# Host-side layout and 8-bit decoding of FFN weights, moved into the next group, in a Mamba block with a quantised FFN

## The chip, the cores and the metric

The kernel runs on one core of a Trainium2 chip. The metric is the device time of one execution in microseconds. The engines are PE (matrix products), DVE and POOL (elementwise), ACT (functions and copies) and SP (here it only issues DMAs). Each engine works through its own list of instructions in order, and waits on semaphores that the other engines raise.

## The reference

The input u has 16 sequences of 256 tokens with 256 channels, in fp32. Two residual blocks follow each other, both with a layer norm behind the sum:

```
x = layernorm(u + mamba(u))
x = layernorm(x + ffn(x))

mamba: zxbcdt = u @ W_in                       # 256 -> 512 (z) + 768 (x, B, C) + 8 (dt)
       xBC = silu(causal conv, 4 taps, of xBC) ; dt = softplus(dt + dt_bias) ; A = -exp(A_log)
       y = ssd(x * dt, A * dt, B, C) + x * D   # scan over the tokens, 8 heads of 64, state 128
       y = y * silu(z) ; y = y * rsqrt(mean(y^2) + eps) * norm_scale ; return y @ W_out
ffn:   gate, up: 256 -> 2048 ; inter = gelu_tanh(gate) * up ; down: 2048 -> 256
       weight = NVFP4_LUT[4-bit code] * scale  # two codes per packed int32, one scale per 32 of K
```

The packed words arrive as int32, of which only the low byte carries two 4-bit codes. The three FFN matrices have 1,572,864 weights together.

## The kernel before, in words

The 4096 tokens are worked through in 8 groups of 512. For each group there is a mixer part (projections, convolution, scan, output projection, first norm) and an FFN part (16 units of 128 hidden channels, second norm). Every fp32 product is made of three products of split operands (a high part "hi" rounded for PE and a low part "lo", the difference): `mm3` in lines 372 to 377.

The order of the work is written out by hand. `SLOTS` (line 31) lists the steps of the mixer in 17 slots: the projections x4, x5, x0..x3 and z0..z3, then the scan of four token tiles t (XT, R, D, Y and so on), then gT, op (output projection), ln1 and ln2. `run` (line 248) walks through the slots of group g and puts one FFN unit of group g-1 behind each slot, so that PE has the units' products while the mixer's chain waits. Behind the slots stand the last `down` products, `uT` of group g+1 (u transposed by PE, then split), F1 (h transposed and split for the FFN), the end of the FFN, and dt and x4 of group g+1. Group 0 has no FFN beside it. There the same places, up to the slot with op0, hold the decoding of the FFN weights, in 12 pieces (`prep`). Groups 1 to 6 are a hardware loop, group 7 is written out, and `run_end` does the last FFN alone.

A piece of `prep` goes round the engines: SP loads 256 KB of words (line 312), DVE turns them into 16-bit floats with six operations (lines 920 to 933), POOL multiplies by the scales into fp32 (line 1030), PE transposes the result (line 546), ACT copies out the high part (line 674), PE subtracts it (line 551) and ACT copies out the low part. F1 of group 0 waits for all twelve. Two of the pieces, and the start of a third, stand ahead of the first x4 on DVE.

In the scan POOL builds R (`R_hi`, `R_lo`, line 1003, in the buffers of uT), which PE needs for D; ACT takes exponentials of D (line 632, tile dec); DVE weights dec (line 823); PE forms Y from it (line 461). DVE's taps of the convolution are line 782, its FFN product is line 896, its low part of the FFN's inner values (in_lo) is line 883.

## Time and profile before

| | |
|---|---|
| three timed runs | 998.45, 999.83, 1000.14 us; median 999.83 |
| span of the profiled execution | 996.1 us, from its first to its last instruction |
| busy PE / DVE / ACT / POOL | 94% / 72% / 45% / 23% of the span |
| mean granted clock of PE | 0.970 |
| moved by DMA | 18.17 MB, mean 18 GB/s |

The device time of the profiled execution itself is not recorded, only its span; it is 3.7 us below the median of the timed runs. A busy PE is a share of time in which some product was in flight, not a share of its peak. The busy digits of the page are tenths of 40 equal slices of 24.9 us.

### The profile page before, as it was taken

What the parts mean: (1) busy time and instruction counts of PE and PEld (TensorE: products, weight loads), DVE (VectorE), ACT (ScalarE), POOL (GpSimd) and SP (SyncE); (2) the same over time, 40 slices, a digit from 0 to 9 for tenths busy, and PEclk for the clock granted to TensorE, in tenths of its full rate; (3) what the DMA queues carried; (4) which work ended last, traced back from release to release, by engine and by line L of the source; (5) the groups of instructions that cost most, each with busy time, mean ns of one, the idle gap of its engine ahead of it and who ended that gap; (6) DMA issues with size and microseconds to landing.
All of it is one profiled execution on the core that took longest, in us unless ns stands there. A gap on an engine that the chain in (4) does not pass through costs nothing.

```text
span 996.1 us, 15844 instructions
## 1 busy us (share of the span) xinstructions
PE 932.5 (94%) x5433; PEld 813.2 (82%) x5433; DVE 721.5 (72%) x1294; ACT 446.3 (45%) x739; POOL 229.2 (23%) x231
## 2 busy tenths in 40 slices
PE   5867879999999999999999999999999999999996
PEld 4655768799888888799888888799888888798885
DVE  6899768676977588666977598666977588676433
ACT  3543344363545444452545454453545444362321
POOL 3247401331034011331034011331034011331000
PEclk8977999999999999999999999999999999999999
DMA  5010010000100010000100010000100010000100
GB/s 157 22 33 21 1 43 1 1 2 22 42 0 0 0 63 0 0 0 21 42 0 0 0 63 0 0 0 21 42 0 0 0 64 1 1 1 1 43 1 21
DMA packets 16036, 18.17 MB, mean 18 GB/s; under 512 B 3430, under 2 KB 14216, under 8 KB 16008
## 3 DMA queue, kind: packets, MB, share of 16 engines
q1 hardware_dynamic: 16008, 17.80, 5.4%
q8 instruction: 17, 0.28, 0.1%
q14 instruction: 11, 0.09, 0.0%
HBM read 9.41 MB, written 4.19 MB: 14 GB/s over the span
## 4 chain that ended last, share of the span: by engine, by line
PE 81%; DVE 12%; issue 2%; ACT 2%; DMA 1%; POOL 1%; SPq 0%; ACTq 0%; POOLq 0%; DVEq 0%
PE mixer L461 6%; PE gate_bank L375 6%; PE gate_bank L377 5%; PE gate_bank L376 5%; PE down L375 5%; PE up_bank L375 5%; PE down L377 5%; PE down L376 5%; PE up_bank L376 5%; PE up_bank L377 5%; PE mixer L375 5%; PE mixer L377 5%; PE mixer L376 5%; DVE dec L823 5%; PE mixer L443 2%
## 5 line engine op out<-in xcount | busy, mean ns | idle before, releaser
L375 PE MATMUL down<-wd_hi,in_hi 128*128 128x256 f32 x512 | 145.3, 284 | 0.1
L377 PE MATMUL down<-wd_hi,in_lo 128*128 128x256 f32 x512 | 144.4, 282 | 0.0
L376 PE MATMUL down<-wd_lo,in_hi 128*128 128x256 f32 x512 | 144.2, 282 | 0.0
L1003 POOL TENSOR_TENSOR uT_hi<-tri,dA_hi 128x1024 fp32r<-128x1024 f32 x32 | 63.6, 1986 | 329.5 <-DVE dA_lo L761 215.7
L782 DVE SCALAR_TENSOR_TENSOR xbc<-mixer,chan,xbc 128x510 f32<-128x510 f32 x144 | 107.3, 745 | 25.3 <-ACT xbc L594 22.9
L650 ACT ACTIVATE in_hi<-act_sb 128x512 fp32r<-128x512 f32 x128 | 80.4, 628 | 91.4 <-PE down L377 63.8
L663 ACT ACTIVATE act_sb<-gate_bank 128x512 f32<-128x512 f32 x128 | 76.4, 597 | 100.1 <-PE gate_bank L377 94.8
L896 DVE TENSOR_TENSOR act_sb<-up_bank,act_sb 128x512 f32<-128x512 f32 x128 | 87.8, 686 | 36.6 <-PE up_bank L377 31.2
L375 PE MATMUL gate_bank<-hT_hi,wg_hi 128*128 128x512 f32 x256 | 109.3, 427 | 0.1
L883 DVE TENSOR_TENSOR in_lo<-act_sb,in_hi 128x512 fp32r<-128x512 f32 x128 | 94.5, 739 | 20.2 <-ACT in_hi L650 20.2
L823 DVE TENSOR_TENSOR dec<-dec,cb 128x1024 f32<-128x1024 f32 x32 | 75.2, 2351 | 43.6 <-ACT dec L632 43.1
L377 PE MATMUL gate_bank<-hT_hi,wg_lo 128*128 128x512 f32 x256 | 102.8, 402 | 0.0
L376 PE MATMUL gate_bank<-hT_lo,wg_hi 128*128 128x512 f32 x256 | 102.4, 400 | 0.0
L375 PE MATMUL up_bank<-hT_hi,wu_hi 128*128 128x512 f32 x256 | 101.5, 397 | 0.0
L376 PE MATMUL up_bank<-hT_lo,wu_hi 128*128 128x512 f32 x256 | 100.9, 394 | 0.0
L375 PEld LDWEIGHTS down<-wd_hi,in_hi 128*128 128x128 f32 x512 | 96.6, 189 | 5.3 <-DVE in_lo L883 0.3
L377 PE MATMUL up_bank<-hT_hi,wu_lo 128*128 128x512 f32 x256 | 100.8, 394 | 0.0
L376 PEld LDWEIGHTS down<-wd_lo,in_hi 128*128 128x128 f32 x512 | 96.4, 188 | 4.9
L377 PEld LDWEIGHTS down<-wd_hi,in_lo 128*128 128x128 f32 x512 | 96.4, 188 | 0.0
L594 ACT ACTIVATE xbc<-mixer,chan 128x512 f32<-128x512 f32 x48 | 37.4, 779 | 101.8 <-PE mixer L377 101.8
L461 PE MATMUL mixer<-xdt,dec 128*128 128x64 f32 x512 | 64.3, 281 | 19.8 <-DVE dec L823 19.8
L461 PEld LDWEIGHTS mixer<-xdt,dec 128*128 128x128 f32 x512 | 61.8, 197 | 23.2 <-issue 23.2
(183 smaller groups left out, 2011.2 us busy)
## 6 DMA issues: line engine op xcount, KB each, us to landing
u_sb<-in_L_attn_u_dram SPq DMA_DIRECT2D x8, 512.0 KB, 3.4
h_res<-h_sb SPq DMA_DIRECT2D x8, 512.0 KB, 2.8
out_dram<-h_res SPq DMA_DIRECT2D x8, 512.0 KB, 2.8
xbc<-in_L_attn_W_in_dram SPq DMA_DIRECT2D x2, 644.0 KB, 8.1
h_res<-L_ffn_gate_W_packed_dram SPq DMA_DIRECT2D x4, 256.0 KB, 4.2
h_res<-n_L_ffn_up_W_packed_dram SPq DMA_DIRECT2D x4, 256.0 KB, 2.7
h_res<-L_ffn_down_W_packed_dram SPq DMA_DIRECT2D x4, 256.0 KB, 2.6
zs<-in_L_attn_W_out_dram SPq DMA_DIRECT2D x1, 512.0 KB, 5.4
```

What stands on the lines that cost most here:

```text
L375: nc.tensor.matmul(dst, lh, rh, start=first, stop=False, skip_group_check=True)
L376: nc.tensor.matmul(dst, lh, rl, start=False, stop=False, skip_group_check=True)
L377: return nc.tensor.matmul(dst, ll, rh, start=False, stop=last, skip_group_check=True)
L461: mm = nc.tensor.matmul(bank(use)[:, h * HP:(h + 1) * HP], dec[:, h, :], xdt[:, h * HP:(h + 1) * HP], start=True, stop=True)
L594: nc.scalar.activation(xbc[:, i, :], bank(f"x{i}")[:, :], ACT.Identity, bias=chan[:, 24 + i:25 + i], scale=chan[:, 18 + i:19 + i]).then_in ...
L650: nc.scalar.activation(in_hi[:, n % 2, :], act_sb[:, n % 2, :], ACT.Copy).then_inc(in_h.sem, 1)
L663: nc.scalar.activation(act_sb[:, n % 2, :], GB[:, :], ACT.Gelu_apprx_tanh).then_inc(gelu_ok.sem, 1)
L782: ins = stt(acc[:, :, d:], src[:, :, 0:SEQ - d], chan[:, c:c + 1], acc[:, :, d:], ALU.mult, ALU.add)
L823: tt(dec[:, :, :], dec[:, :, :], cb[:, 2 * (i % 2):2 * (i % 2) + 1, :].to_broadcast([P, H, P]), ALU.mult).then_inc(W_ok.sem, 1)
L883: tt(in_lo[:, n % 2, :], act_sb[:, n % 2, :], f32(in_hi[:, n % 2, :]), ALU.subtract)\
L896: tt(act_sb[:, n % 2, :], UB[:, :], act_sb[:, n % 2, :], ALU.mult).then_inc(inter_ok.sem, 1)
L1003: ins = tt(R, mask, f32(step[:, i, :]).unsqueeze(2).to_broadcast([P, H, P]), ALU.mult)
```

## The change

The host now lays out the inputs: u also transposed, the convolution and norm constants as one table with channels on partitions, and the FFN words and scales as 24 chunks of 128 x 2 x 256 words, transposed, with the scales repeated per row. Nothing is transposed on PE any more but values that the kernel computes. u transposed is loaded straight into the tile of x2 and x3 (`u32`); ACT copies its high part and POOL subtracts the low part. u itself is loaded into `h_sb`, where op adds to it in place. W_in is loaded and split in three parts (B, C and dt; x; z).

A chunk is decoded in two halves. "early": DVE spreads the low byte, shifts the signs, joins magnitude and sign to two 8-bit floats (three operations on 256 elements), and POOL multiplies them by the scales into an fp32 buffer that all chunks but chunk 1 share. "late": ACT copies the high part and issues the load of the chunk after next, POOL subtracts the low part. The codes stand for 1/64 of the value, and the factor is given back by the gelu's scale, the FFN product and the residual sum. Chunks 0 to 5 are decoded in group 0, chunks 6 to 23 in group 1, between the mixer steps and the units of group 0's FFN, by two tables. The units wait for the chunks that they read. Group 1 is written out, and the loop runs over groups 2 to 6.

```diff
-BF16 = mybir.dt.bfloat16
+FP8 = mybir.dt.float8e4
-SPREAD = 2**6 + 2**18
-MAGNITUDES, SIGNS = 0x01C001C0, 0x80008000 - 2**32
-USES = (["uT0", "uT1", "dt", "x4", "x5", ...
+SPREAD = 2**2 + 2**14
+MAGNITUDES, SIGNS = 0x001C001C, 0x00800080
+CODE_SCALE = 64.0
+USES = (["dt", "x4", "x5", ...
...
+PREP_0 = {"x5": [("late", 0), ("early", 1)], "x0": [("late", 1), ("early", 2)], "z0": [("late", 2)],
+          "Y0": [("early", 3)], "D1": [("late", 3), ("early", 4)], "Y1": [("late", 4), ("early", 5)],
+          "XT2": [("late", 5)]}
+PREP_1 = {0: [("early", 6)], "x0": [("late", 6), ("early", 7)], 1: [("late", 7), ("early", 8)],
+          "x1": [("late", 8), ("early", 9)], 2: [("late", 9), ("early", 10)], "x2": [("late", 10), ("early", 11)],
+          3: [("late", 11), ("early", 12)], "x3": [("late", 12), ("early", 13)], 4: [("late", 13), ("early", 14)],
+          "XT0": [("late", 14)], 5: [("early", 15)], 6: [("late", 15), ("early", 16)],
+          "Y0": [("late", 16), ("early", 17)], 7: [("late", 17), ("early", 18)], 8: [("late", 18), ("early", 19)],
+          "Y1": [("late", 19), ("early", 20)], 9: [("late", 20), ("early", 21)], 10: [("late", 21), ("early", 22)],
+          "Y2": [("late", 22), ("early", 23)], 11: [("late", 23)]}
...
 # SP, at the start
-            load_codes(0)
-            load_scales(g_sc, gate_s, gsc_in)
...
+            sp.dma_start(u32, uT_v[0]).then_inc(uT_in.sem, 16)
+            sp.dma_start(bc_raw, win_v[:, :, B0:NIN]).then_inc(bc_in.sem, 16)
+            sp.dma_start(x_raw, win_v[:, :, X0:B0]).then_inc(x_in.sem, 16)
+            sp.dma_start(z_raw, win_v[:, :, 0:X0]).then_inc(z_in.sem, 16)
             sp.dma_start(wout_raw, W_out.rearrange("(j p) d -> p j d", p=P)).then_inc(wout_in.sem, 16)
+            sp.dma_start(h_sb[:, :, :], u_v[0]).then_inc(u_in.sem, 16)
...
+            def load_uT(g):
+                xt3, k = ready("XT3")
+                wait_for((xt3, g - 1, k))
+                sp.dma_start(u32, uT_v[g]).then_inc(uT_in.sem, 16)
...
+            def load_u(g):
+                wait_for((hres_ok, g - 1, 1), (U_ready, g - 1, 1))
+                sp.dma_start(h_sb[:, :, :], u_v[g]).then_inc(u_in.sem, 16)
...
 # PE
-                if kind == "uT":
-                    wait(pe, u_in, g, 1)
...
             def down(n, f):
                 wait(pe, in_l, f, n + 1)
+                if n % 2 == 0 and isinstance(f, int) and f == 0:
+                    pe.wait_ge(wt_lo.sem, 3 * (n // 2) + 3)
...
-                        pe.wait_ge(wt_lo.sem, 2 * UNITS)
...
                 elif kind == "unit":
+                    if n % 2 == 0 and isinstance(f, int) and f == 0:
+                        pe.wait_ge(wt_lo.sem, 3 * (n // 2) + 2)
...
+            pe.wait_ge(win_ok.sem, 2)
             mixer("x4", 0)
-            run(0, False, first_mixer, ffn, prep)
-            with pe.Fori(1, GROUPS - 1) as g:
+            run(0, False, first_mixer, ffn)
+            run(1, False, mixer, ffn)
+            with pe.Fori(2, GROUPS - 1) as g:
...
 # ACT
+                    wait(act, uT_in, g, 1)
                     for k in range(KT):
-                        wait_ready(act, f"uT{k}", g)
-                        nc.scalar.activation(uT_hi[:, k, :], bank(f"uT{k}")[:, :], ACT.Copy).then_inc(uT_h.sem, 1)
+                        nc.scalar.activation(uT_hi[:, k, :], u32[:, k, :], ACT.Copy).then_inc(uT_h.sem, 1)
...
+            def load_chunk(c):
+                nc.scalar.dma_start(chunk_in(c), ffn_w[:, c, :, :]).then_inc(chunk_landed[c % 2].sem, 16)
+            def prep(part, c):
+                if part != "late":
                     return
+                act.wait_ge(valued.sem, c + 1)
+                nc.scalar.activation(prep_dst(c)[0], chunk_out(c), ACT.Copy).then_inc(wt_hi.sem, 1)
+                if c + 2 < CHUNKS:
+                    load_chunk(c + 2)
...
 # DVE
-                    tt(act_sb[:, n % 2, :], UB[:, :], act_sb[:, n % 2, :], ALU.mult).then_inc(inter_ok.sem, 1)
+                    stt(act_sb[:, n % 2, :], UB[:, :], CODE_SCALE, act_sb[:, n % 2, :], ALU.mult, ALU.mult)\
+                        .then_inc(inter_ok.sem, 1)
...
+            def prep(part, c):
+                if part != "early":
                     return
+                word = chunk_in(c)[:, 0, :]
+                low_bytes = word.bitcast(U8).rearrange("p (d w) -> p d w", w=4)[:, :, 0]
+                signs = chunk_out(c)[:, 1, :].bitcast(I32)
+                dve.wait_ge(chunk_landed[c % 2].sem, 16 * (c // 2 + 1))
+                ts(word, low_bytes, float(SPREAD), None, ALU.mult).then_inc(spread.sem, 1)
+                if c >= 2:
+                    dve.wait_ge(wt_lo.sem, before(c) + 1)
+                dve.wait_ge(spread.sem, c + 1)
+                ts(signs, word, 2, SIGNS, ALU.logical_shift_left, ALU.bitwise_and).then_inc(shifted.sem, 1)
+                dve.wait_ge(shifted.sem, c + 1)
+                stt(word, word, MAGNITUDES, signs, ALU.bitwise_and, ALU.bitwise_or).then_inc(coded.sem, 1)
...
 # POOL
+                if kind == "uT":
+                    for k in range(KT):
+                        wait(pool, uT_h, g, k + 1)
+                        tt(uT_lo[:, k, :], u32[:, k, :], f32(uT_hi[:, k, :]), ALU.subtract).then_inc(uT_l.sem, 1)
...
+            def prep(part, c):
+                if part == "early":
+                    codes = chunk_in(c)[:, 0, :].bitcast(FP8).rearrange("p (d a w) -> p a d w", a=2, w=2)[:, :, :, 0]
+                    scales = chunk_in(c)[:, 1, :].bitcast(F32).unsqueeze(1).to_broadcast([P, 2, CW])
+                    pool.wait_ge(coded.sem, c + 1)
+                    tt(chunk_out(c), codes, scales, ALU.mult).then_inc(valued.sem, 1)
+                else:
+                    hi, lo = prep_dst(c)
+                    pool.wait_ge(wt_hi.sem, c + 1)
+                    tt(lo, chunk_out(c), f32(hi), ALU.subtract).then_inc(wt_lo.sem, 1)
```

In the tables a name stands for a mixer step and a number for a unit; the halves behind it are put right behind that step on each engine. `before(c)` is the chunk that used the shared buffer last.

## Rows read from the trace of the kernel before

**Rows 1.** Page, part 2: busy tenths and granted clock in 40 slices.
```profile
PE   5867879999999999999999999999999999999996
...
DVE  6899768676977588666977598666977588676433
...
PEclk8977999999999999999999999999999999999999
```

**Rows 2.** Stretches: length, busy PE PEld DVE ACT POOL (instructions), clock, DMA share, GB/s.
```profile
20.00:100.00 80.00, 60.27 (x297) 49.88 (x296) 73.19 (x124) 35.03 (x64) 35.85 (x27) 0.81 0.09 27
132.03:245.21 113.18, 111.06 (x642) 97.36 (x643) 80.08 (x138) 52.48 (x86) 23.17 (x22) 0.97 0.03 10
```

**Rows 3.** Timeline of group 0, PE and DVE: start, length, engine, line, operation.
```profile
17.60 0.77 PE L375 MATMUL mixer<-uT_hi,win_hi 128*128 128x512 f32 x1
23.74 0.19 DVE L728 TENSOR_TENSOR dtx<-mixer,dtb 128x32 f32<-128x32 f32 x1 [1.57 <-PE mixer L386]
40.17 0.41 DVE L920 TENSOR_SCALAR h_res<-h_res 128x512 int32<-128x512 uint8 x1
42.55 0.69 DVE L933 TENSOR_TENSOR act_sb<-act_sb,h_res 128x512 int32<-128x512 int32 x1
64.05 0.18 DVE L761 TENSOR_TENSOR dA_lo<-dA,dA_hi 128x32 fp32r<-128x32 f32 x1
110.07 2.80 DVE L823 TENSOR_TENSOR dec<-dec,cb 128x1024 f32<-128x1024 f32 x1
131.57 1.38 DVE L878 TENSOR_SCALAR h_sb<-h_sb,mv,lnr 128x256 f32<-128x256 f32 x4 [1.48 <-POOL lnr L990]
133.80 1.06 PE L510 MATMUL gate_bank<-ident,h_sb 128*128 128x128 f32 x4
```

**Rows 4.** Page, part 6: DMA issues, KB each, us from issue to landing.
```profile
u_sb<-in_L_attn_u_dram SPq DMA_DIRECT2D x8, 512.0 KB, 3.4
```

**Rows 5.** Groups by line and shape: xcount, busy us, mean ns of one.
```profile
L944 DVE TENSOR_TENSOR wout_lo<-zs,wout_hi 128x1024 fp32r<-128x1024 f32 x1 | 1.2, 1219 | 0.0
L953 DVE TENSOR_SCALAR after_r<-tri 128x128 fp32r<-128x128 f32 x1 | 0.2, 219 | 0.0
L929 DVE TENSOR_SCALAR h_res<-h_res 128x512 int32<-128x512 int32 x12 | 5.1, 426 | 0.0
L854 DVE SCALAR_TENSOR_TENSOR h_sb<-mixer,rms,u_sb 128x256 f32<-128x256 f32 x32 | 15.4, 480 | 44.9 <-PE mixer L377 44.9
L650 ACT ACTIVATE in_hi<-act_sb 128x512 fp32r<-128x512 f32 x128 | 80.4, 628 | 91.4 <-PE down L377 63.8 <-DVE act_sb L896 27.6
L1030 POOL TENSOR_TENSOR h_sb<-act_sb,g_sc 128x512 f32<-128x512 bf16 x8 | 8.7, 1103 | 15.7 <-PE up_bank L546 13.9 <-DVE act_sb L933 1.7
```

**Rows 6.** Timeline of the first loop group: R on POOL, in_lo on DVE beside it.
```profile
172.50 1.72 DVE L883 TENSOR_TENSOR in_lo<-act_sb,in_hi 128x512 fp32r<-128x512 f32 x1
...
190.99 1.90 POOL L1003 TENSOR_TENSOR uT_hi<-tri,dA_hi 128x1024 fp32r<-128x1024 f32 x1 [10.49 <-PE mixer L453]
```

**Rows 7.** Timeline of group 0, PE: Y of the first and the third tile.
```profile
78.14 3.65 PE L461 MATMUL mixer<-xdt,dec 128*128 128x64 f32 x16 [2.40 <-DVE dec L823]
...
113.02 1.97 PE L461 MATMUL mixer<-xdt,dec 128*128 128x64 f32 x16 [0.69 <-DVE dec L823]
```

**Rows 8.** Timeline of the first loop group, DVE: first taps of x2 and x3.
```profile
157.90 0.75 DVE L782 SCALAR_TENSOR_TENSOR xbc<-mixer,chan,xbc 128x510 f32<-128x510 f32 x1 [1.01 <-ACT xbc L594]
...
164.89 0.75 DVE L782 SCALAR_TENSOR_TENSOR xbc<-mixer,chan,xbc 128x510 f32<-128x510 f32 x1 [2.06 <-ACT xbc L594]
```

**Rows 9.** Timeline of a boundary of the loop, PE and DVE.
```profile
691.17 0.69 DVE L883 TENSOR_TENSOR in_lo<-act_sb,in_hi 128x512 fp32r<-128x512 f32 x1
...
691.30 1.04 PE L398 MATMUL mixer<-ident,u_sb 128*128 128x128 f32 x8
692.17 0.64 PE L510 MATMUL gate_bank<-ident,h_sb 128*128 128x128 f32 x4
...
694.54 0.39 PE L375 MATMUL mixer<-uT_hi,win_hi 128*128 128x512 f32 x1
```

More of the change, by code:

```diff
@@ L42, in stages @@
         order += [("mixer", name) for name in slot]
-        upto = min((n + 1) * len(units) // slots, len(units))
-        order += [(kind, r) for r in units[at:upto]]
+        upto = min((n + 1) * len(units) // (len(SLOTS) - 1), len(units))
+        order += [("unit", r) for r in units[at:upto]]
         at = upto
@@ L248, in run @@
         def run(g, last, mixer, ffn, prep=None):
-            if prep:
-                order = stages("prep", range(2, UNITS + 1), BEFORE_H)
-            else:
-                order = stages("unit", range(NF), len(SLOTS) - 1)
-            for kind, item in order:
+            for kind, item in stages(range(NF) if not isinstance(g, int) or g else ()):
                 if kind == "mixer":
                     mixer(item, g)
-                elif kind == "prep":
-                    prep(item)
                 else:
                     ffn(kind, item, g - 1)
-            if not prep:
+                if prep:
+                    for part, c in (PREP_1 if g else PREP_0).get(item, ()):
+                        prep(part, c)
+            before_it = not isinstance(g, int) or g > 0
+            if before_it:
                 ffn("down", NF - 2, g - 1)
@@ L765, in mixer @@
                 kind, i = split_name(name)
-                if kind == "uT":
-                    for k in range(KT):
-                        wait(dve, uT_h, g, k + 1)
-                        tt(uT_lo[:, k, :], bank(f"uT{k}")[:, :], f32(uT_hi[:, k, :]), ALU.subtract)\
-                            .then_inc(uT_l.sem, 1)
-                elif kind == "dt":
+                if kind == "dt":
                     for k in range(3):
@@ L1076 @@
     arrays, args = {}, []
-    for name in _INS:
-        a = _np.ascontiguousarray(inputs[name])
+    for name, a in _laid_out(inputs).items():
+        a = _np.ascontiguousarray(a)
         arrays[f"in_{name}_dram"] = a
```

319 lines of the change are left out of this document (123 added, 196 removed).

## The prediction

> **What bounds the kernel now.** The slices were read first. From the seventh slice on PE is at nine tenths or more to the end; in the first five it is not, while DVE stands at 8 to 9 between the third and the fifth, and the clock falls there [rows 1]. The busy time by stretch says the same in numbers: from 20 to 100 us DVE works 73.2 of 80 us and PE 60.3, while in the first loop group (132 to 245 us) PE works 111.1 of 113.2 and DVE only 80.1 [rows 2]. So there are two regimes. Group 0 is a serial chain on DVE that carries the mixer and the decoding of the weights in twelve pieces; groups 1 to 7 are bound by PE. The timeline gives the marks of group 0 [rows 3]: x4 starts on PE at 17.60, the dt chain on DVE at 23.74, the last split of dA ends at 64.2, the third weighting of the decay tile (t = 2) ends at 112.87, the normalised h at 132.95, and the transposes of h (step F1) start at 133.80. A group of the loop then costs about 113 us (113.2 in the first, from one uT step to the next [rows 2]).
>
> **The change, part by part.** The sum is taken as a difference to the profiled execution: its span is 996.1 us, the median of the timed runs 999.83, so 3.7 us lie around it, and they are kept.
>
> **1. Prologue.** The transposes of u and of the constants on PE, the two pieces decoded by DVE ahead of the split of W_in, and the order "all of W_in first" go. The x4 product now wants uT split, and only the B, C and dt columns of W_in. uT (512 KB) is first in SP's queue; such a load takes 3.4 us alone [rows 4], say landed at 4.7 beside the others. Two copies on ACT at 0.63 [rows 5] and two differences on POOL follow. POOL's 1024-element product takes 1.90 [rows 6], so 512 elements about 1.0: ready at about 8.2. The 270 KB of columns are put at 6.3, then one copy and one difference: 8. So x4 starts near 8.5 instead of 17.6. On DVE a_neg now waits for ACT's exponential behind three copies of W_in, and piece 0 stands ahead of dt, but both end before PE has finished x4 and dt, which took from 17.60 to 23.7. The dt chain starts at about 14.5: **9.2 us earlier**, at the lowest 5 (loads late by 4), at most 11.
>
> **2. Group 0 without most of the decoding.** One old piece is six DVE operations; piece 4 runs from 40.17 to 43.2, so 3.0 us undisturbed [rows 3], and those beside POOL's work take more. From the dt chain to the split of dA DVE has four of them, 12.0 us, put at 14.4 because one waits for POOL, and wout_lo, which moves to POOL, 1.1 of its 1.2 [rows 5]. A new piece is three operations on 256 elements. The 512-element forms of the first two take 0.41 [rows 3] and 0.43 [rows 5], a like operation on 128 elements 0.22, so 256 elements take about 0.28 each; a three-operand operation on 256 elements takes 0.48 [rows 5]. With the waits between them that is 1.1 us. Two such pieces (1 and 2) lie in this stretch, and blocking by POOL is put at 1 us. So the 40.5 us from 23.74 to 64.2 become 40.5 - 15.5 + 3.2 = 28.2, and counted from 14.5 dA is split at 42.7.
>
> From there to the third weighting it was 48.7 us with five pieces between. Stepping through the scan (R on POOL 3.8, two instructions as in [rows 6], D on PE, two exponentials, weighting, Y on PE, y and zs on DVE) gives 36.4. Of the five pieces' time (15 us undisturbed, more beside R) much only filled this latency, and pieces 3 to 5 come in at 1.1 each. PE has less to do, so Y will often run at 1.2 GHz: its sixteen records took 3.65 us there and 1.97 at 2.4 GHz [rows 7]; 3.65 is taken for the first two. The third weighting ends at 79.1. From it to the normalised h the trace has 20.1 us at full clock. To this come 3 us for a clock that may stay down (between 0 and 6), and 1.5 us because POOL now splits uT of group 1 in the moment in which DVE normalises h. F1 starts near 103.8 instead of 133.8: **30 us earlier** (20 to 38). The wait for u at 128 to 132 us goes too, but h is ready only at 132.95, so it brings nothing beyond.
>
> **3. Group 1 takes 18 pieces.** Each adds 1.1 us on DVE, a product and a difference on POOL, a copy (0.63) and a DMA issue on ACT. POOL's product with 16-bit codes is 1.10 [rows 5]; that with 8-bit codes is in no row, and 1.05 is taken undisturbed, with 2.1 as the upper end. The pieces use one fp32 buffer, so a piece's signs on DVE wait for the difference of the piece before: DVE, POOL, ACT, POOL, DVE in series, about 3.2 us from a piece's codes to the release. Queued behind that wait on DVE are the taps, the weighting and the FFN's products, for which PE waits.
>
> In the x stages DVE has two pieces per 7.0 us, and it has little idle time there: 1.01 and 2.06 us ahead of the first tap of two such stages [rows 8]. 5.5 us busy, 2.2 for two pieces, 0.4 of waiting and 1.0 of blocking make 9.1. Blocking is seen where in_lo took 1.72 us while POOL computed R [rows 6], against 0.69 [rows 9]; a stage has six operations of that kind, and POOL is busy half of it. Three such stages and the first, full one put DVE 11 us behind at the end of unit 4. In the scan POOL's queue puts R behind a product, and the difference of the next piece behind R (3.8 us): pieces 17, 20 and 23 hold DVE about 4 us each. Half of that was idle before; three times 2.3 makes 7. Clock dips of PE add 2. **Group 1 is longer by 20 us.** Bounds: DVE's own work would fit (80.1 + 18 x 1.1 = 100 of 113), which gives 0; all four operations of each piece in series are 18 x 3.8 = 69, less 33 of DVE's idle time, which gives 36. 20 is nearer to the measured crowding of the x stages.
>
> The Trainium skill (SBUF — State Buffer, Who interferes with whom) says that a DVE instruction with two SBUF inputs and a GpSimd instruction that reads SBUF exclude each other, "the second one to issue **fully blocks**". The 1.72 us agree [rows 6]. If each of the 36 added POOL operations held DVE for its whole length, 1 us, that would be 36 us in place of some 9, and the end at 1014: it is counted with the slower rival.
>
> **4. Every later boundary.** The eight transposes of u on PE, from 691.30 to F1's start at 692.17, go [rows 9]. Then F1 comes 0.87 earlier, but x4 waits for POOL: ACT copies uT ahead of F1's copies, DVE's in_lo, with two operands in SBUF, runs from 691.17 to 691.86, and two differences of 1.0 behind it end at 694.0 with their waits, where x4 could start at 694.54 - 0.87 = 693.67. So 0.55 is left, six times: **3.3 us** (1 to 5). The Trainium skill (GPSIMD Engine Reference, Performance versus the Vector engine) puts a two-input operation at 4497 ns for 2048 elements, by estimate 1.12 us for 512; with it 0.3 is left, 1.8 in all. The FFN products and the residual sums turn into three-operand forms; such a form on 510 elements takes 0.75 [rows 8], a two-operand one on 512 elements 0.69 [rows 9], so at most 16 x 0.06 = 1 us of DVE per group, costed at nothing because PE's full queue covers it; without that cover it is 1 us a group. The DMAs of uT (from XT3 on), of u into h_sb and of the pieces (256 KB, so under the 3.4 us of 512 KB [rows 4]) land ahead of their readers; if a piece came late, DVE would wait for it, and the taps behind it. ACT's queue now issues 22 of them between its copies; an issue's cost on ACT is in no row, 0 to 0.5 us is taken, beside ACT's idle time (52.5 of 113 us busy [rows 2]).
>
> Sum: -30 + 20 - 3.3 = -13.3; 999.8 becomes **986.5 us**.
>
> **The rivals.** (a) *Hidden after all:* group 1 stays PE-bound and grows by 4 us: 999.8 - 30 + 4 - 3.3 = 970.5. For it speaks that all engines but PE have room on average; against it that they have none in the x stages. (b) *POOL paces group 1, slower than before:* the place is the series DVE, POOL, ACT, POOL with one buffer. If the 8-bit product takes 2.1 us, 18 x 1.05 = 19 come on top of 20: 1005.5. It decides from 33 us of growth on, that is from a product of about 1.8 us; the full blocking above ends on the same side. For it: POOL's queue also holds R. Against: POOL was busy 23 of 113 us. (c) *Group 0 gains only half:* the scan's latency and the low clock leave 15 us: 1001.5. For it: PE has long gaps there already and the clock falls in them [rows 1]. Against: DVE is busy 91% of this stretch. (d) *The weights come late*, so that units wait on the split of their block, and the change does not hide what it means to hide: the pieces are planned some three units, about 20 us, ahead, and PE slows with DVE; this would add 5 to 10.
>
> **How the numbers follow.** Forecast 0.54, (a) 0.15, (b) 0.15, (c) 0.12, (d) 0.04. The range of the forecast alone is 975 to 999; with (a) and most of (c) and (d) it becomes 970 to 1004, leaving out the tails of (a) and (b). A measurement of this kernel can tell about 0.2%, 2 us. Faster by more: nearly all of the forecast, all of (a) and a part of (c) and (d), 0.74; within: 0.08; slower: (b) and half of (c), 0.18.
>
> **What would show it.** Right: F1 at 97 to 110 us; DVE busy well below nine tenths before it; in group 1 a period of 125 to 145 us from F1 to F1, with DVE's idle time ended by POOL's differences at pieces 17, 20 and 23, and PE waiting for DVE's products; later periods about half a us shorter than before, with x4 waiting for uT_lo by a few tenths. Wrong: a period of group 1 near 113 or above 150; POOL's product above 1.8 us; F1 after 115.

## The result, and the profile after

The changed kernel takes 992.04 us (median) where the kernel before, measured beside it, takes 998.01: a ratio of 0.9954, with a 95% interval of 0.9935 to 0.9973. The forecast was 986.5 us, a gain of 13.3; the gain is 4.6 us by the ratio, 6.0 by the medians and 5.7 by the spans of the two profiled executions (996.1 and 990.4). Seven of the twenty timed executions of the changed kernel took 996 to 1000 us at a lower granted clock (0.945 to 0.953) and the other thirteen 988 to 992 (0.957 to 0.959), which is why the ratio gives less than the medians; the profiled one, 992.12 us, is of the thirteen. The sign and the range held, the size did not. By the marks of the prediction:

| mark, us | before | forecast | after |
|---|---|---|---|
| x4 starts on PE | 17.60 | 8.5 | 9.50 |
| dt chain starts on DVE | 23.74 | 14.5 | 15.64 |
| last split of dA ends | 64.2 | 42.7 | 47.7 |
| third weighting (t = 2) ends | 112.9 | 79.1 | 87.2 |
| F1 of group 0 | 133.80 | 103.8 | 111.38 |
| F1 to F1 of group 1 | 112.12 | 132.1 | 138.40 |
| the six later periods, sum | 670.88 | 667.6 | 661.13 |

Group 0 gains 22.4 us and not 30; group 1 loses 26.3 and not 20; the later groups gain 9.8 and not 3.3; from the last F1 to the end it is 79.5 us against 79.3. The sum is -22.4 + 26.3 - 9.8 + 0.2 = -5.7.

The page of the changed kernel, busy tenths and granted clock in 40 slices, which answers to [rows 1]:

```profile
PE   5467686879999999999999999999999999999996
...
DVE  5857698876877668776887678776978588676433
...
POOL 3355246772133220531134121432035021331000
PEclk9657898989999999999999999999999999999998
```

DVE is no longer full in the first slices, as forecast, but PE is not fuller there, and the stretch in which PE misses its nine tenths now reaches to the ninth slice, where it reached to the sixth. The stretches of group 0, of group 1 (F1 to F1) and of a later group, to be held against [rows 2] (length, busy PE, PEld, DVE, ACT, POOL with instructions, clock, DMA share, GB/s):

```profile
20.00:100.00 80.00, 50.38 (x204) 40.35 (x202) 58.95 (x98) 21.35 (x41) 36.63 (x29) 0.68 0.09 26
111.38:249.78 138.40, 116.07 (x633) 98.76 (x633) 110.64 (x187) 61.41 (x104) 71.41 (x58) 0.93 0.14 42
359.74:469.51 109.77, 108.26 (x644) 94.84 (x645) 83.42 (x150) 53.40 (x88) 28.25 (x27) 1.00 0.06 19
```

In group 0 DVE works 59 of 80 us and the clock stands at 0.68: the chain is now one of hand-overs between the engines. In group 1 POOL has 71 us of work where a later group has 28. The timeline of group 0 (start, length, engine, line, operation, idle time before and what ended it), which answers to [rows 3]:

```profile
9.50 0.77 PE L372 MATMUL mixer<-uT_hi,win_hi 128*128 128x512 f32 x1 [9.50 <-DVE wdt L926]
...
16.09 1.97 DVE L714 SCALAR_TENSOR_TENSOR dte<-dtx 128x32 f32<-128x32 f32 x1
...
32.45 0.63 ACT L647 ACTIVATE wd_hi<-unpacked 128x512 fp32r<-128x512 f32 x1 [6.17 <-POOL unpacked L991]
...
32.99 1.04 ACT L656 ACTIVATE wout_hi<-zs 128x1024 fp32r<-128x1024 f32 x1
...
33.93 0.76 ACT L566 ACTIVATE xbc<-mixer,chan 128x512 f32<-128x512 f32 x1
...
34.73 0.75 DVE L758 SCALAR_TENSOR_TENSOR xbc<-mixer,chan,xbc 128x510 f32<-128x510 f32 x1 [2.26 <-ACT xbc L566]
...
79.70 0.63 ACT L647 ACTIVATE wd_hi<-unpacked 128x512 fp32r<-128x512 f32 x1 [3.75 <-POOL unpacked L991]
...
80.24 0.16 ACT L595 ACTIVATE e<-mixer 128x8 f32<-128x8 f32 x1
...
80.45 0.53 PE L440 MATMUL mixer<-uT_hi,after_r 128*128 128x512 f32 x1 [4.49 <-ACT e L595]
...
82.07 2.29 DVE L795 TENSOR_TENSOR xtail<-xdt,dec 128x512 f32<-128x512 f32 x1 [1.56 <-ACT dec L604]
...
84.40 2.80 DVE L799 TENSOR_TENSOR dec<-dec,cb 128x1024 f32<-128x1024 f32 x1
...
108.00 2.53 POOL L959 TENSOR_TENSOR uT_lo<-xbc,uT_hi 128x512 fp32r<-128x512 f32 x2
108.14 3.18 DVE L854 TENSOR_SCALAR h_sb<-h_sb,mv,lnr 128x256 f32<-128x256 f32 x4 [1.48 <-POOL lnr L952]
...
111.38 1.12 PE L498 MATMUL gate_bank<-ident,h_sb 128*128 128x128 f32 x4 [6.83 <-DVE h_sb L854]
```

Twice ScalarE (ACT in the rows) stands waiting for POOL's product of a piece, 6.17 us for piece 2 and 3.75 us for piece 5, and what is queued behind that copy is needed: the first tap of x1 (DVE idle 2.26 us), and e of t = 2, for which PE's D waits 4.49 us. One small dt operation takes 1.97 us beside POOL, two more take 0.88 and 1.40, where such operations take 0.2, and the normalised h takes 3.18 instead of 1.38.

### The profile page after: what moved, and what is told of

Same layout as the page of the kernel before. It is cut to its first block, busy times and chain, and to the rows that moved or that the text cites. A ratio compares the mean times of both kernels' runs of the same rounds, so it can differ in the third digit from the quotient of the medians.

```text
span 990.4 us, 15067 instructions
## 1 busy us (share of the span) xinstructions
PE 900.9 (91%) x5152; PEld 781.8 (79%) x5152; DVE 716.8 (72%) x1275; ACT 434.1 (44%) x716; POOL 291.1 (29%) x270
## 4 chain that ended last, share of the span: by engine, by line
PE 39%; issue 32%; POOL 14%; DVE 12%; ACT 2%; DMA 1%; POOLq 0%; DVEq 0%; SPq 0%; ACTq 0%
POOL uT_lo L969 5%; PE mixer L372 4%; PE mixer L374 3%; PE mixer L373 3%; PE gate_bank L372 3%; PE up_bank L372 3%; PE gate_bank L374 3%; PE gate_bank L373 3%; PE up_bank L373 3%; POOL uT_hi L969 3%; PE up_bank L374 3%; PE mixer L449 2%; PE down L372 2%; PE down L374 2%; PE down L373 2%
## 5 line engine op out<-in xcount | busy, mean ns | idle before, releaser
L859 DVE TENSOR_TENSOR in_lo<-act_sb,in_hi 128x512 fp32r<-128x512 f32 x128 | 103.3, 807 | 21.2 <-ACT in_hi L622 21.2
L872 DVE SCALAR_TENSOR_TENSOR act_sb<-up_bank,act_sb 128x512 f32<-128x512 f32 x128 | 87.6, 685 | 33.1 <-PE up_bank L374 27.9
L799 DVE TENSOR_TENSOR dec<-dec,cb 128x1024 f32<-128x1024 f32 x32 | 69.7, 2179 | 40.2 <-ACT dec L604 39.5
L449 PE MATMUL mixer<-xdt,dec 128*128 128x64 f32 x512 | 66.3, 286 | 19.5 <-DVE dec L799 19.5
L449 PEld LDWEIGHTS mixer<-xdt,dec 128*128 128x128 f32 x512 | 64.3, 204 | 22.5 <-issue 22.5
```

The source lines that it names most:

```text
L449: mm = nc.tensor.matmul(bank(use)[:, h * HP:(h + 1) * HP], dec[:, h, :], xdt[:, h * HP:(h + 1) * HP], start=True, stop=True)
L799: tt(dec[:, :, :], dec[:, :, :], cb[:, 2 * (i % 2):2 * (i % 2) + 1, :].to_broadcast([P, H, P]), ALU.mult).then_inc(W_ok.sem, 1)
L859: tt(in_lo[:, n % 2, :], act_sb[:, n % 2, :], f32(in_hi[:, n % 2, :]), ALU.subtract)\
L872: stt(act_sb[:, n % 2, :], UB[:, :], CODE_SCALE, act_sb[:, n % 2, :], ALU.mult, ALU.mult)\
```

## The experiments

All runs but `before_rotated` are edits of the changed kernel. The ratios are to the kernel before on the same chip. F1(0), the start of F1 of group 0, and the time of group 1 (F1 to F1), both in us, come from the one profiled execution of each run, so that differences of 1 or 2 us in these columns prove little. The last column is the mean granted clock of the 15 us after F1(0). The runs with a span in place of a ratio leave out a part of the work and were executed once.

| run | ratio [95%] or span | F1(0) | group 1 | clock |
|---|---|---|---|---|
| changed kernel | 0.9954 [0.9935, 0.9973] | 111.4 | 138.4 | 0.88 |
| late_moved | 0.9914 [0.9891, 0.9937] | 104.5 | 142.0 | 0.64 |
| ut_dve | 0.9908 [0.9892, 0.9925] | 109.2 | 138.3 | 0.89 |
| both | 0.9871 [0.9846, 0.9896] | 103.6 | 138.6 | 0.87 |
| pe_busy | 0.9932 [0.9915, 0.9949] | 115.6 | 137.1 | 1.00 |
| late_moved_warm | 0.9889 [0.9864, 0.9914] | 104.4 | 141.9 | 0.66 |
| no_pieces | span 968.1 | 111.5 | 114.0 | 0.62 |
| no_dve_part | span 980.0 | 112.8 | 124.5 | 0.62 |
| small_pool | span 969.6 | 110.6 | 116.5 | 0.89 |
| pool_unwaited | span 991.9 | 111.8 | 139.4 | 0.61 |
| diff_dve | 0.9949 [0.9933, 0.9966] | 111.5 | 135.4 | 0.89 |
| both_diff_dve | 0.9848 [0.9831, 0.9864] | 103.8 | 140.4 | 0.58 |
| spread | 0.9809 [0.9784, 0.9833] | 108.4 | 134.7 | 0.60 |
| spread_warm | 0.9796 [0.9782, 0.9809] | 108.0 | 129.5 | 1.00 |
| r_first | 0.9910 [0.9885, 0.9935] | 104.2 | 148.2 | 0.59 |
| banks_before | 1.0002 [0.9982, 1.0021] | 111.6 | not read | |
| before_rotated | 0.9931 [0.9906, 0.9955] | 134.9 | 111.2 | |

**Group 0: late_moved, ut_dve, both.**

```diff
-          ... "z0": [("late", 2)],
+          ... "x1": [("late", 2)],
...
-          "XT2": [("late", 5)]}
+          "D2": [("late", 5)]}
```

> Group 0 only: ScalarE's copy of piece 2 moves from behind z0 to behind x1, that of piece 5 from behind the transposes of t = 2 to behind the exponentials of t = 2 (and POOL's difference with each). Theory (the copies stood on the path): in the changed kernel ScalarE waited for POOL's product ahead of the first tap of x1 (DVE idle 2.3 us there) and ahead of the exponentials of t = 2 (PE's D of t = 2 only at 80.45 us, the xtail at 82.1, though DVE was ready at 78.3). So F1 of group 0 starts 4 to 6 us earlier, at 105.5 to 107.5 us instead of 111.4, and the whole kernel gains 4 to 6 us. Rival (another wait ends at the same time: DVE's own work and the weighting set these marks): F1 stays within 1 us of 111.4.

F1(0) starts 6.9 us earlier; group 1 gives 3.6 back. D of t = 2 no longer waits for ScalarE but for R:

```profile
73.81 0.50 PE L440 MATMUL mixer<-uT_hi,after_r 128*128 128x512 f32 x1 [1.27 <-POOL uT_lo L969]
```

So the two copies, with POOL's differences that move with them, were on the path. The gain is above the 4 to 6 us that were expected; for the whole kernel the intervals still overlap. A part of it may be PE's, for the clock from 20 to 100 us is 0.83 here and 0.68 in the changed kernel, and Y of t = 1 takes 2.4 us instead of 3.6. For `ut_dve` the difference of uT goes from POOL's `mixer` to DVE's, but for group 0:

```diff
-                if kind == "uT":
+                if kind == "uT" and isinstance(g, int) and g == 0:
```

> uT_lo of groups 1 to 7 is split by DVE again, out of u32 in SBUF, as hT_lo is; only uT of group 0 stays on POOL. Theory A (POOL's split blocks DVE at the end of group 0 and delays x4 by little later): the normalisation of h in group 0 falls back from 3.2 to 1.4 us and F1 of group 0 starts 1.8 us earlier; the later periods change by less than 0.5 us; the kernel gains about 2 us. Theory B (the later groups gained 1.3 us each because DVE no longer splits uT): each later period grows by about 1.0 us, from 109.8 to 110.8, and the kernel loses 3 to 5 us.

Theory A: the normalisation is back at 1.38 us, F1(0) comes 2.15 us earlier, and the loop's periods go from 109.8 to 109.3. By the ratios the kernel gains 4.6 us, more than the 2 that were expected. `both` joins the two edits.

> The two edits late_moved and ut_dve together, on the changed kernel. Theory (their gains lie at different places and add): F1 of group 0 at 102.4 us (111.4 less 6.9 less 2.1), later periods 109.3 us; group 1 138 to 142 us, as PE's clock at its start may be low for 10 us as in late_moved; the kernel is 9 to 12 us faster than the changed one, that is at 980 to 984 us. Rival (one covers the other): F1 at 104 or later and 985 to 988 us.

F1(0) comes 7.8 us earlier, of the 9.0 that the two gains add up to: 103.6 us, between the theory's 102.4 and the rival's 104; the clock from 20 to 100 us is 0.73 here, and not the 0.83 of `late_moved`. The later periods keep their 109.3. The profiled execution took 981.6 us, inside the expectation, but the median, 985.3 us, lies in the rival's 985 to 988, so the addition is shown only in part.

**The clock: pe_busy, late_moved_warm.** PE gets products that nobody reads in its waiting times of group 0 (`late_moved_warm`: 22, behind op3 alone).

```diff
+                junk({"z0": 8, "z1": 8, "z2": 8, "z3": 16, "XT0": 8, "D0": 16, ...}.get(name, 0))
```

> In group 0 PE gets products that nobody reads (up to 24 behind a step, into a bank that is free there) behind the steps after which it waits longest. Theory (the low granted clock of group 0, 0.66 to 0.70, lengthens the scan and the tail): the granted clock between 50 and 111 us rises above 0.85, Y of t = 0 to 2 takes about 2.0 us instead of 3.65, 3.65 and 3.41, and F1 of group 0 starts 4 to 7 us earlier, at 104 to 107 us. Rival (PE's latency is covered by DVE, or the extra products stand in the way of the real ones): F1 stays between 110 and 114 us.

The clock rises (0.91 from 20 to 60 us, 0.83 to 100 us, then 1.00), Y of t = 1 and 2 takes 1.97 and 1.90 us, and yet F1(0) comes 4.2 us later, beyond the rival's 114 too. No gain from a faster PE shows. How much of one the added products hide by standing in the way of the real ones is not separated: the 16 behind D of t = 2 alone take 5.57 us.

> late_moved, with 22 products that nobody reads on PE behind the last product of W_out in group 0, in the 7 us in which PE waits for the normalised h. Theory (late_moved lost in group 1 what it does not show in the total because PE, after 6.8 us of waiting, ran F1, x4 and the first unit at 1.2 GHz until 115 us): F1 of group 0 stays at 104.5 to 105.5 us, the clock of the 15 us after F1 is 1.00 and not 0.5 to 0.6, and group 1 takes 137 to 139 us and not 142; the kernel gains 2 to 4 us on late_moved. Rival (the 3.5 us come from the pieces' new order): group 1 stays above 141 us.

The clock fell all the same (0.66), and group 1 stayed at 141.9. PE stood idle for 1.76 us ahead of F1, less than the 2.63 us of `spread_warm` below, where the clock held; why it fell here stays open, and so does the run's question. The column of clocks suggests an answer: the runs with the same 18 pieces in group 1 that start it at 0.87 or more take 137.1 to 138.6 us, and `late_moved` and its variant, at 0.64 and 0.66, some 3.5 us more. `spread` and `spread_warm`, which differ in the added products alone, differ by 5.1 us in group 1. Runs are compared with that in mind below.

**Group 1: what a piece costs.** `no_pieces` leaves pieces 6 to 23 out; `no_dve_part` leaves out DVE's share; `small_pool` cuts POOL's two operations to 32 of 256 columns.

```diff
+                        if c < 6:
+                            prep(part, c)
```

```diff
-                if part != "early":
+                if part != "early" or c >= 6:
                    return
```

```diff
+                    some = slice(0, CW if c < 6 else 32)
-                    tt(chunk_out(c), codes, scales, ALU.mult).then_inc(valued.sem, 1)
+                    tt(chunk_out(c)[:, :, some], codes[:, :, some], scales[:, :, some], ...)
...
```

> Leaves out the decoding of pieces 6 to 23 (their three DVE operations, POOL's product and difference, ScalarE's copy and their loads); the FFN of every group reads the weights of the first two blocks instead, in as many products of the same shape. It measures what the pieces cost group 1 in all. Theory (the 18 pieces are the whole growth): F1 to F1 of group 1 falls from 138.4 to 110 to 114 us, at most 4 us over a loop group (109.8) for the low clock at its start. Rival (a part of the growth is not the pieces: the cold start after PE's idle time ahead of F1, the tail of group 0): 116 to 125 us. Group 0 and the later groups stay as they are.

> Leaves out the three DVE operations of pieces 6 to 23; POOL's product reads zeros of another tile in the same form, and everything else of the pieces stays (product, copy, difference, load, PE's waits). It measures DVE's share of group 1. Theory as in the prediction (DVE's own 1.1 us per piece in its full x stages, and the waits of the pieces behind R): group 1 falls by 14 to 19 us, to 119 to 124. Rival (the series POOL, ScalarE, POOL, with ScalarE's waits for the product and the blocking of DVE by POOL, sets the pace): it falls by less than 8 us, to 130 or more.

> POOL's product and difference of pieces 6 to 23 work on 32 of the 256 columns (the rest of those weights is not decoded, and the FFN reads the weights of the first two blocks); DVE's operations, ScalarE's copies, the loads and every wait stay. It measures what the length of POOL's operations costs group 1. Theory (1.28 us of POOL, twice a piece, hold DVE's small operations up, stand ahead of R and make ScalarE wait): group 1 falls from 138.4 us by 8 to 12, to 126 to 130, and DVE's small dt operations take 0.2 us again. Rival (the hand-overs between DVE, POOL and ScalarE and DVE's own work set the pace whatever POOL's length): it falls by less than 5 us.

Without the pieces group 1 takes 114.0 us, so the growth is theirs. Without DVE's operations it is 124.5 us, 13.9 less, a hair short of the theory's 14; as this run starts group 1 at 0.62 and the changed kernel at 0.88, the share may be larger by some of the 3.5 us. With short POOL operations, at an equal clock of 0.89, it falls by 21.9, to 116.5, more than its theory gave, though every operation, copy and wait of DVE and ScalarE stays. An x stage then takes 7.0 us, as in the kernel before, and not 9.5. So POOL's length is the price. The shares don't add, and one reason stands in the rows: DVE's operations of a piece are themselves longer beside POOL (L896: 772 ns, against 399 with short POOL operations). The groups of DVE's instructions in group 1 (count, busy us, mean ns, idle before) of the changed kernel:

```profile
L896 DVE TENSOR_SCALAR packed<-packed 128x256 int32<-128x256 uint8 x18 | 13.9, 772 | 0.0
...
L859 DVE TENSOR_TENSOR in_lo<-act_sb,in_hi 128x512 fp32r<-128x512 f32 x16 | 12.7, 792 | 1.0 <-ACT in_hi L622 1.0
L872 DVE SCALAR_TENSOR_TENSOR act_sb<-up_bank,act_sb 128x512 f32<-128x512 f32 x16 | 10.9, 684 | 2.4 <-PE up_bank L374 1.7 <-ACT act_sb L635 0.6
...
L731 DVE SCALAR_TENSOR_TENSOR dtp<-dtp,dtq 128x32 f32<-128x32 f32 x7 | 5.0, 715 | 0.0
```

The same groups in `small_pool`:

```profile
L859 DVE TENSOR_TENSOR in_lo<-act_sb,in_hi 128x512 fp32r<-128x512 f32 x16 | 11.5, 717 | 0.0
L872 DVE SCALAR_TENSOR_TENSOR act_sb<-up_bank,act_sb 128x512 f32<-128x512 f32 x16 | 11.0, 687 | 3.5 <-PE up_bank L374 2.2 <-ACT act_sb L635 1.1
...
L896 DVE TENSOR_SCALAR packed<-packed 128x256 int32<-128x256 uint8 x18 | 7.2, 399 | 0.0
...
L731 DVE SCALAR_TENSOR_TENSOR dtp<-dtp,dtq 128x32 f32<-128x32 f32 x7 | 1.3, 183 | 0.0
```

Its whole group 1, by stretches as above:

```profile
110.64:227.10 116.46, 110.15 (x632) 95.66 (x633) 92.35 (x187) 61.71 (x104) 37.36 (x58) 0.97 0.17 50
```

The same 187 instructions keep DVE 110.6 us in the one and 92.4 in the other: 18.3 us of DVE are time in which POOL held it up. An operation with an operand in PSUM (L872) takes 684 and 687 ns and is not touched; a dt operation on 32 elements takes 715 instead of 183. The Trainium skill (SBUF — State Buffer, Who interferes with whom) says that a DVE instruction with two SBUF inputs, and a `tensor_scalar` in a mode that uses both ports, exclude a GpSimd instruction that reads SBUF, and that one with at most one SBUF input outside those modes does not. These rows agree, for L896 if its form is one of those modes, which no row here shows.

POOL's queue also holds R, and ScalarE waits for POOL's products, so three roads lead from POOL's length to PE. What ended PE's idle time in group 1 of the changed kernel tells them apart (us in total, times, longest):

```profile
PE up_bank L372 <- DVE act_sb L872: 8.1, 5, 2.2
...
PE mixer L419 <- DVE dA_lo L742: 6.4, 1, 6.4
PE mixer L440 <- ACT e L595: 5.4, 1, 5.4
PE mixer L440 <- POOL uT_lo L969: 1.7, 2, 1.5
```

The row between them, 6.8 us, is the wait ahead of F1 itself. Of PE's 22.3 us of idle time behind it DVE ends 15.2, with two rows of 0.5 and 0.2 that are not shown, and R only 1.7. The 5.4 us are the fault of group 0 once more: at t = 2 a copy that waits for POOL's product stands ahead of e.

```profile
204.30 0.63 ACT L647 ACTIVATE wd_hi<-unpacked 128x512 fp32r<-128x512 f32 x1 [5.29 <-POOL unpacked L991]
...
206.47 0.79 PE L440 MATMUL mixer<-uT_hi,after_r 128*128 128x512 f32 x1 [5.45 <-ACT e L595]
```

In `small_pool` PE is idle for 6.3 us in all, 16.0 less. The other 5.9 of the 21.9 us are PE's own busy time, at a mean clock of 0.93 in the changed kernel and 0.97 in `small_pool`.

`pool_unwaited` asks whether it is the holding up, or the series in which ScalarE and DVE wait for POOL. It leaves the loads of pieces 8 to 23 out, and DVE's first operation waits for the product of two pieces before instead:

```diff
+                    act.wait_ge(coded.sem, c + 1)
+                    nc.scalar.activation(prep_dst(c)[0], f32(wd_hi[:, 0:2, :]), ACT.Copy)...
...
-                    dve.wait_ge(wt_lo.sem, before(c) + 1)
+                    dve.wait_ge(wt_lo.sem, min(before(c) + 1, 6))
```

> POOL does product and difference of pieces 6 to 23 in full length, but into the place of the lower part, which no group reads here (the FFN reads the weights of the first two blocks); ScalarE copies another tile in the same form and waits only for DVE's codes, DVE's signs do not wait for the difference, and only pieces 6 and 7 are loaded. POOL still stands ahead of its own R. Theory E (POOL's operations cost by holding up DVE's operations while they run, wherever they stand): group 1 stays at 130 us or more, and DVE's small dt operations still take 0.65 to 0.8 us. Theory S (they cost through the series product, copy, difference, next signs, for which ScalarE and DVE stand waiting): group 1 falls to 122 us or less. Between the two, each has a part.

Theory E: 139.4 us, some 136 if the 3.5 us of its low clock are taken off, and the dt operation is still held (groups of DVE in group 1):

```profile
L735 DVE SCALAR_TENSOR_TENSOR dtp<-dtp,dtq 128x32 f32<-128x32 f32 x7 | 4.6, 659 | 0.0
```

DVE's waits for the differences, 6.3 us in the changed kernel, are gone, and taking the waits for POOL away was so worth some 2 to 3 us at most. ScalarE's part of the series is not taken out whole: it waits 35.1 us for DVE's codes where it waited 45.6 us for POOL's products, and PE still waits 4.1 us for e. `diff_dve` then moves the difference of pieces 6 to 23 to DVE:

```diff
+                    if c >= 6:
+                        dve.wait_ge(wt_hi.sem, c + 1)
+                        tt(lo, chunk_out(c), f32(hi), ALU.subtract).then_inc(wt_lo.sem, 1)
```

> On the changed kernel, the difference of pieces 6 to 23 is made by DVE (0.69 us for such a form) and not by POOL (1.28 us); the product stays on POOL. Theory (POOL's length is what a piece costs, as small_pool bears out with 116.5 us): halving it is worth more than 18 x 0.69 us of DVE, and group 1 falls from 138.4 to 126 to 132 us. Rival (DVE has no room for 12.4 us more: 83.5 + 18 + 12.4 = 114 us of its own beside POOL's products): group 1 stays at 136 us or grows.

> 'both' with the difference of pieces 6 to 23 on DVE. Theory: group 0 as in 'both' (F1 at 103 to 104 us), group 1 126 to 133 us, later periods 109.3 us, and 972 to 979 us in all, 6 to 12 us faster than 'both'. Rival (DVE is full): within 2 us of 'both' or slower.

In `diff_dve` group 1 gains 3.0 us, less than the theory and more than the rival gave. On top of `both` it does not gain: 140.4 us at a clock of 0.58, against 126 to 133 expected. In both cases the intervals of the whole kernel overlap and nothing is shown.

**Another place for the pieces: spread, spread_warm, r_first.**

```diff
+          "D0": [("early", 3)], "D1": [("late", 3), ("early", 4)], "Y1": [("late", 4)], "D2": [("early", 5)],
+          "XT3": [("late", 5), ("early", 6)], "D3": [("late", 6), ("early", 7)], "Y3": [("late", 7)],
+          "op2": [("early", 8)]}
...
+PREP_1 = {0: [("late", 8), ("early", 9)], 1: [("late", 9), ("early", 10)], ...
```

> As 'both', with another place for the pieces: 3 and 5 behind the D of their step in place of behind its Y, 6 to 8 in the tail of group 0, so that group 1 has 15, one and not two in each x stage (four of them in the first 45 us instead of eight), and none whose difference stands behind R on POOL with the next piece's signs waiting. Theory (DVE is full in the x stages and POOL's queue holds the pieces in the scan): group 0 keeps its time within 2 us of 'both', the x stages of group 1 take 8.0 to 8.5 us instead of 9.5, and group 1 takes 129 to 134 us; the kernel is 4 to 9 us faster than 'both'. Rival (the pieces cost the same 1.4 us wherever they stand): group 0 grows by 3 to 4 us, group 1 shrinks by as much, and the time stays within 2 us of 'both'.

F1(0) comes 4.8 us later than in `both`, more than either side gave, and group 1, with x stages of 7.0 us, is 3.9 us shorter (134.7, just above the theory's 134), though its start runs at 0.60 and that of `both` at 0.87. Its median, 980.1 us, is 5.1 below that of `both`, and the intervals are apart, so theory holds for the total and rival for the division between the groups. The spans of the two profiled executions differ by 0.8 us only (979.9 and 979.1), so no profile here shows where the 5 us come from.

> 'spread', with 10 such products behind the last product of W_out in group 0. Theory (the same low clock at the start of group 1 cost 'spread' 3.5 us): F1 of group 0 at 108 to 109.5 us, group 1 at 130.5 to 132.5 us (134.7), and the kernel 2 to 4 us faster than 'spread', 976 to 978.5 us. Rival: no gain, 979 to 982 us, because the products end too early or push F1 back.

Here the clock does stay up with the added products: 1.00 after F1, and 129.5 us, 1 us below the expectation. With 977.25 us, 0.9796, it is the fastest kernel of the study and beats both; the gain on `spread` itself, 2.9 us, is inside overlapping intervals. PE's longest wait in its group 1 is again D of t = 2 behind ScalarE, 7.8 us, with two copies ahead of e that wait for POOL; moving them was not tried.

For `r_first` a piece's product follows R in POOL's queue, and later pieces stand nearer to their due times:

```diff
+          "R1": [("early", 3)], "R2": [("late", 3), ("early", 4)], "Y1": [("late", 4)],
+          "R3": [("early", 5)], "D3": [("late", 5)]}
...
+          6: [("late", 11)], "R1": [("early", 12)], "XT1": [("late", 12), ("early", 13)], 7: [("late", 13)],
```

> As 'both', with the pieces placed by POOL's queue: in both groups a piece's product stands behind R and not ahead of it, its difference ahead of the next R; the first x stages of group 1 take one piece each (6 to 9), and the rest follows up to the last units' due times. All 18 pieces stay in group 1. Theory (R held in POOL's queue, and two pieces in DVE's full x stages, cost what DVE's busy time does not explain): F1 of group 0 at 99 to 103 us (103.6), group 1 at 129 to 135 us (138.6), and the kernel 5 to 12 us faster than 'both'. Rival (a piece costs the same 1.4 us at every place): within 2 us of 'both', 982 to 986 us.

Both were wrong: PE waited for the lower parts of the weights, 16.7 us in group 1 (waits of PE: us in total, times, longest):

```profile
PE gate_bank L373 <- POOL wu_lo L1000: 16.7, 4, 6.9
```

**The later groups: banks_before, before_rotated.** USES gave up two of its names, and so every later use of the mixer banks moved by two places. The timeline of a loop group of the kernel before, and after it that of the changed kernel, ScalarE, DVE and PE at t = 1:

```profile
412.85 1.28 ACT L632 ACT_TABLE_LOAD   x1 [2.73 <-PE mixer L453]
...
415.26 2.89 DVE L823 TENSOR_TENSOR dec<-dec,cb 128x1024 f32<-128x1024 f32 x1 [3.66 <-ACT dec L632]
...
418.30 1.97 PE L461 MATMUL mixer<-xdt,dec 128*128 128x64 f32 x16 [0.83 <-DVE dec L823]
```

```profile
413.14 1.28 ACT L604 ACT_TABLE_LOAD   x1
...
416.92 2.37 DVE L799 TENSOR_TENSOR dec<-dec,cb 128x1024 f32<-128x1024 f32 x1 [2.33 <-ACT dec L604]
...
420.31 1.89 PE L449 MATMUL mixer<-xdt,dec 128*128 128x64 f32 x16
```

Before, ScalarE's table load stood behind a wait for PE; now it stands ahead of it and is over when D arrives, and PE's wait of 0.83 us at Y is gone. At t = 3 the rotation did the reverse: there the load stood ahead before (at 438.37), and now stands behind a wait of 2.73 us (at 443.01), but PE has no wait at Y there either way. The two runs put the rotation back, or do it alone:

```diff
-USES = (["dt", "x4", ...
+USES = (["uT0", "uT1", "dt", "x4", ...
```

```diff
-USES = (["uT0", "uT1", "dt", ...
+USES = (["none0", "none1", "uT0", "uT1", "dt", ...
```

> The two uses uT0 and uT1 stand at the head of the rotation of the four mixer banks again, each with one transpose of one column, so that every later use has the bank that it had before the change; u is still laid out by the host. Theory A (which bank a use has decides whether the table load of the exponentials of t = 1 carries the wait for Y or stands ahead of it): the load falls behind the wait for D again, the weighting of t = 1 comes 1.3 us later, PE waits 0.8 us ahead of Y of t = 1 in each loop group, the periods grow from 109.8 to 110.6 or 110.8 and the kernel loses 4 to 6 us. Theory B (the periods are shorter for want of the transposes alone): the periods grow by 0.1 to 0.2 us, PE has no wait ahead of Y of t = 1, and the kernel loses at most 1.5 us.

> The kernel before with two more uses at the head of the rotation of the mixer banks, each one transpose of one column per group, so that every later use has the bank that it has in the changed kernel; nothing else of the change. Theory (the bank decides where the table load of t = 1 stands): the load stands ahead of the wait for D, PE's wait of 0.83 us ahead of Y of t = 1 goes, and fewer falls of the clock follow it: each later period goes from 111.2 or 112.7 to 110.3 to 110.7, and the kernel gains 5 to 9 us, as much as the whole change did. Rival (something else of the change made the later groups shorter): periods of 111 or more and a gain under 2 us.

`banks_before` has the load behind the wait and the 0.83 us again, and the ratio 1.0002, which is 4.8 us back, as theory A gave: without the rotation the change moves nothing that can be measured. Its periods are not read, as its profiled execution, with a span of 1008.7 us, lies far above its median of 1000.0.

```profile
424.93 1.28 ACT L611 ACT_TABLE_LOAD   x1 [2.73 <-PE mixer L447]
...
430.38 1.86 PE L455 MATMUL mixer<-xdt,dec 128*128 128x64 f32 x15 [0.83 <-DVE dec L806]
```

`before_rotated` has the load ahead and no wait there, and gains 6.9 us by the ratio, as much as the whole change within the intervals. Its profiled execution, 995.3 us, is its slowest, and gains 2.6 us in span only; its periods alternate:

```profile
358.04:468.30 110.26, 108.99 (x657) 95.76 (x656) 84.53 (x151) 53.42 (x88) 25.33 (x24) 1.00 0.04 14
468.30:580.19 111.89, 110.60 (x657) 97.06 (x655) 84.61 (x151) 53.41 (x88) 25.33 (x24) 0.98 0.04 14
```

A period at 1.00 is 0.9 us shorter than such a one of the kernel before, 111.16; the others hold a fall of the clock worth 1.6 us. The Trainium skill (ScalarE: Activation LUTs, What ACT_TABLE_LOAD costs) gives some 1283 ns for a load, and the rows have 1.28 us.

## Why the prediction was right or wrong

**Step 1 (prologue)** was late by 1.0 us: x4 began at 9.50, because the 264 KB of columns landed at 7.4 and not at 6.3. The dt chain was late by 1.1.

**Step 2 (group 0)** failed in its size: 7.6 us of the 30 are missing, 1.1 of them from step 1. A piece at 1.1 us of DVE was right (0.28, 0.29 and 0.43 with the waits between them). The step that failed is "stepping through the scan", and the 28.2 us ahead of it: both put the pieces on DVE alone and never asked what ScalarE's copies stand in front of. It waited in order for POOL's product, with a needed convolution and a needed exponential behind it; two moved copies bring F1 to 104.5, with 103.8 forecast. That these lie so near is in part luck: `late_moved` has the higher clock, and in it the dt chain starts 1.9 us late and the stretch to the split of dA takes 29.6 us and not 28.2, while the scan (35.7) and the tail (22.9 against 24.7) come out shorter than summed. Blocking was undersized in group 0 as well: the three slow dt operations ahead of the split lose 3.7 us, where 1 was put. In the changed kernel the stretch from the third weighting to F1 came out as summed (24.2 against 24.7), POOL's uT_lo beside the normalisation included: 1.8 us there, with 1.5 put. F1 at 111.4 lies outside the 97 to 110 that the prediction named as its sign.

**Step 3 (group 1)** named the right stages and the wrong price. The mis-sized term is the blocking, 1.0 us a stage and "some 9" in all: it measured 18.3 us of DVE, and POOL's length made 21.9 us of group 1. x stages take 9.5 us, with 9.1 forecast, but that is luck: in `small_pool`, where DVE keeps its two pieces a stage, they take 7.0, so 2.5 us are POOL's and DVE's own work, which carried the forecast, is hidden there. The waits behind R at pieces 17, 20 and 23 were priced at 7; DVE does wait 6.3 us for differences, at 15, 17 and 23, but with these waits gone at most 2 to 3 us came back. ScalarE's wait ahead of e, 5.4 us of PE's idle time, was no term of the sum. POOL's product took 1.28 us undisturbed, where 1.05 was put. Full blocking of 36 operations was listed at 36 us and set aside with a rival; about half of it was true.

**Step 4 (later boundaries)** was right in what it priced and blind to the rest. Taken at a clock of 1.00 a period is 111.16 us before, 110.26 with the rotation alone and 109.76 after: the rotation gives 0.90, and all else 0.50, where 0.55 was forecast for the transposes less the wait for uT_lo. No run takes the transposes away alone. The wait is there, 0.17 us:

```profile
362.54 0.50 PE L372 MATMUL mixer<-uT_hi,win_hi 128*128 128x512 f32 x1 [0.17 <-POOL uT_lo L959]
```

Six times 1.40 are 8.4 of the 9.8 us; the rest is that the six periods hold 2.6 us over their quiet length, and 3.9 before, for falls of the clock. The rotation stood in the diff, in the names taken out of USES, and no part of the prediction asked what else it moves.

**The rivals.** Of (b) the place was right, POOL, and the mechanism mostly wrong: not the one buffer but, for the greater part, the time in which POOL holds DVE; growth stayed under its 33 us. (c), the low clock, is there (0.68), and its share is not separated: `late_moved`, which gets most of the missing time back, has 0.83, while `pe_busy`, at 0.91 and 0.83, shows no gain. (d) did not come in the changed kernel and did, for 16.7 us, where `r_first` planned the pieces later. (a) is excluded by 138.4 us.

So the errors were +7.6, +6.3 and -6.4 us: a gain put too high, a loss put too low, and a gain that came from elsewhere. Without that last one, which the prediction did not foresee, nothing measurable is left of the gain (`banks_before`): that the sign came out right was luck.

## What to carry to other kernels

Price work on POOL beside a full DVE by the greater part of its length (here 34 us of POOL's work made 21.9 us of the group), not by a small fraction of it, and follow each moved instruction through the queue of every engine that it touches: a copy that waits in ScalarE's queue delays all that stands behind it. When a list that assigns buffers in rotation changes its length, look for what moves with it; here that side effect was worth as much as the whole gain. A step that gains ahead of a stretch at a low clock may give part of it back, so read the granted clock behind it.

## What was not expected of the hardware

POOL's product of 8-bit codes with fp32 scales took 1.28 us for 512 elements, the same as its fp32 difference (1.26 to 1.30). An operation of DVE on 32 elements took up to 1.97 us beside POOL, ten times its 0.19, and POOL was held in turn: R's second half took 2.88 us where DVE's weighting had begun first, and 1.90 alone. A DMA issue on ScalarE's queue took 0.33 us beside a running copy. PE's clock after a wait of 5 to 8 us ahead of F1 came out either near 0.6 or at 0.87 to 0.89 over the next 15 us, in kernels that differ little; between `spread` and `spread_warm`, at 0.60 and 1.00, group 1 differs by 5.1 us.
